# Another order of the opening: feature loads, statistics, masks, the first list and own sums interleaved anew

### What is the reference?

```python
h = jnp.maximum(_layernorm(x), 0.0)                 # x: 5000 x 128, f32
A = adj * (y @ y.T)                                 # adj: 5000 x 5000 of 0 and 1, y: one-hot, 16 classes
A = A / jnp.maximum(jnp.sum(jnp.abs(A), axis=1, keepdims=True), 1e-12)
x = x + 0.9 * (A @ h) + 0.1 * h0
h = jnp.maximum(_layernorm(x), 0.0)
x = x + jax.nn.relu(jnp.concatenate([h, adj @ h], axis=1) @ weight + bias)
```

### What was edited?

Chunk 1 gets the home `slot0`, chunks 2 to 4 the ring. The pieces of features are issued ahead of chunks 1, 2, 3 and 3 (before: 2, 3, 4, 5). On TensorE masks were 14 tiles ahead of sums; now no sum is issued until tile 14's turn, then tiles 0 to 11 are caught up by the turn of tile 17, and from there sums lag by 4 tiles. The making of list 0 is moved behind `sum_own(9)`, in the turn of tile 17; VectorE does `hot_part(0)`, the statistics of pieces 2 and 3 and `finish_list(0)` in one block behind tile 14's mask, and those of pieces 0 and 1 behind tiles 4 and 9. `place_part(1)` moves from the end of the own tiles into the first listed tile. ScalarE's order follows, and GpSimd splits 6 strips (before 7) ahead of the first gathers.

```diff
--- before.py
+++ after.py
@@ -60,16 +60,17 @@
     CHUNK = OWN_TILES
     CHUNKS = TILES // CHUNK
 
-    HOMES = ("keep", "ring0", "ring1", "ring2", "slot0", "slot1", "ring0", "ring1")
+    HOMES = ("keep", "slot0", "ring0", "ring1", "ring2", "slot1", "ring0", "ring1")
     RING = 3
     WARMING = 24
     MASK_ROWS = 96
     Y_ROW = MASK_ROWS - y_t.shape[0]
-    X_AFTER = 2
-    AHEAD = 14
+    X_AFTER = (1, 2, 3, 3)
+    SUMS_FIRST = {13: 0, 14: 1, 15: 2, 16: 4, 17: 12}
+    LIST_AT = 10
     SLOTS = 3
     NODE_SLOTS = 4
-    EARLY_STRIPS = 7
+    EARLY_STRIPS = 6
     GROUPS = TILES // SIDE
     GROUP = SIDE * G
     MASKED = 6
@@ -315,10 +316,11 @@
             def _(sp):
                 sp.dma_start(raw[Y_ROW:MASK_ROWS, SLOTS - 1, :], y_t).then_inc(yt_loaded, 16)
                 for c in range(CHUNKS):
-                    if X_AFTER <= c < X_AFTER + X_PIECES:
-                        tiles = slice((c - X_AFTER) * PIECE, (c - X_AFTER + 1) * PIECE)
-                        sp.dma_start(x_all[:, tiles, :], x_nodes[:, tiles, :]).then_inc(x_loaded[c - X_AFTER], 16)
-                    if c == X_AFTER + X_PIECES:
+                    for k in range(X_PIECES):
+                        if X_AFTER[k] == c:
+                            tiles = slice(k * PIECE, (k + 1) * PIECE)
+                            sp.dma_start(x_all[:, tiles, :], x_nodes[:, tiles, :]).then_inc(x_loaded[k], 16)
+                    if c == HOMES.index("slot1") + 1:
                         sp.dma_start(x1[:, 0:OWN_TILES, :], h0_own).then_inc(h0_loaded, 16)
                     tiles = slice(c * CHUNK, (c + 1) * CHUNK)
                     earlier = [e for e in range(c) if HOMES[e] == HOMES[c]]
@@ -402,17 +404,18 @@
                         make_own_mask(1)
                     nc.tensor.matmul(bank(4 + again % 2).rearrange("p (a n) -> p a n", n=P), zeros16[:, :],
                                      zeros16[:, :].unsqueeze(1).to_broadcast([P, BANK // P, P]), start=True, stop=again < WARMING - 2)
-                for t in range(2 - AHEAD, TILES):
-                    if t + AHEAD < TILES:
-                        make_own_mask(t + AHEAD)
-                    if t + AHEAD == TILES + 2:
-                        place_part(1)
-                    if t + AHEAD == PARTS[0][1] + 2:
+                sums = 0
+                for t in range(2, TILES + 1):
+                    until = TILES if t == TILES else 0 if t < min(SUMS_FIRST) else SUMS_FIRST.get(t, t - 4)
+                    while sums < until:
+                        if sums == LIST_AT:
+                            list_part(0)
+                        sum_own(sums)
+                        sums += 1
+                    if t < TILES:
+                        make_own_mask(t)
+                    if t == PARTS[0][1] + 1:
                         place_part(0)
-                    if t + AHEAD == PARTS[0][1] + 7:
-                        list_part(0)
-                    if t >= 0:
-                        sum_own(t)
 
                 def turn_moving(g):
 
@@ -488,6 +491,8 @@
                         continue
                     g, q = divmod(n, GROUPS)
                     add_up(n)
+                    if g == 0 and q == 4:
+                        place_part(1)
                     if g == 1 and q == 2:
                         list_part(1)
                     if g == 2 and q == 1:
@@ -551,12 +556,22 @@
                                          accum_out=some_own[0:ROWS, c:c + 1], saturate=False).then_inc(own_counted, 1)
 
 
-                for c in range(CHUNKS):
-                    k = c - X_AFTER
-                    if 0 <= k < X_PIECES:
-                        root(k)
-                        for s in range(k * PIECE // SIDE, (k + 1) * PIECE // SIDE):
-                            rectify(s)
+                def rectify_piece(k):
+                    for s in range(k * PIECE // SIDE, (k + 1) * PIECE // SIDE):
+                        rectify(s)
+
+                root(0)
+                rectify_piece(0)
+                count_own(0)
+                root(1)
+                rectify_piece(1)
+                count_own(1)
+                root(2)
+                count_own(2)
+                rectify_piece(2)
+                root(3)
+                rectify_piece(3)
+                for c in range(3, CHUNKS):
                     count_own(c)
 
                 def copy_moving(g):
@@ -735,19 +750,24 @@
                     nc.vector.tensor_copy(index[0:G, at:at + n], listed[0:G, at:at + n]).then_inc(list_ready, 1)
 
                 for t in range(TILES):
-                    c, step = divmod(t, CHUNK)
-                    k = c - X_AFTER
-                    if 0 <= k < X_PIECES and step == 0:
-                        measure(k)
                     mask_own(t)
-                    if 0 <= k < X_PIECES and step == 1:
-                        invert_piece(k)
+                    if t == 4:
+                        measure(0)
+                    if t == 6:
+                        invert_piece(0)
+                    if t == 9:
+                        measure(1)
+                    if t == 11:
+                        invert_piece(1)
                     if t == PARTS[0][1] - 1:
                         need_part(0)
-                    if t == PARTS[0][1] + 2:
+                        measure(2)
                         hot_part(0)
-                    if t == PARTS[0][1] + 7:
+                        invert_piece(2)
+                        measure(3)
                         finish_list(0)
+                    if t == PARTS[0][1] + 1:
+                        invert_piece(3)
                 need_part(1)
 
                 def check(g, i):
```

### What did one profiled run look like?

The page is one execution under the profiler, slowest core; times in us unless marked ns, Lnnn a source line. Parts: engine busy times, 40 slices in busy tenths (PEclk is TensorE's granted clock), DMA queues, the critical chain, the costliest instruction groups (busy, mean ns, idle before and its releaser), DMA issues.

```text
span 254.5 us, 5669 instructions; the slowest of 8 cores (248.8 to 254.5 us)
## 1 busy us (share of the span) xinstructions
PE 196.4 (77%) x2076; PEld 157.3 (62%) x2076; DVE 196.9 (77%) x521; ACT 160.7 (63%) x311; POOL 141.8 (56%) x153
## 2 busy tenths in 40 slices
PE   1974493778988777999777789779699877999830
PEld 0321272656987666788566668658478766887530
DVE  3179989797763999979985988887769897467991
ACT  2251956656932796498676689668579867887200
POOL 7000739389892195578664878777568787310100
PEclk9995577599979999999999999999799999999855
DMA  7999999968999984339999999999899996300010
GB/s 181 328 317 321 304 322 317 342 197 288 237 309 314 315 300 113 108 128 290 300 286 312 289 297 303 315 278 279 287 265 278 321 292 209 116 5 0 0 53 6
DMA packets 8769, 60.59 MB, mean 238 GB/s; under 512 B 1848, under 2 KB 2105, under 8 KB 4020
## 3 DMA queue, kind: packets, MB, share of 16 engines
q0 software_dynamic: 6256, 43.02, 54.6%
q1 hardware_dynamic: 2482, 17.18, 21.1%
HBM read 67.20 MB, written 0.33 MB: 265 GB/s over the span
## 4 chain that ended last, share of the span: by engine, by line
PE 37%; DVE 21%; POOL 17%; DMA 11%; issue 10%; ACT 1%; POOLq 0%; DVEq 0%; ACTq 0%
PE psum L453 12%; DMA x_all<-node_rows,index 11%; PE psum L363 9%; POOL raw L976 6%; PE psum L437 5%; DVE masked_own L689 5%; POOL x_all L985 5%; DVE junk L764 4%; PE psum L352 4%; PE psum L403 3%; POOL x L996 3%; PE psum L461 2%; DVE stats L666 2%; DVE row_hot L718 2%; POOL raw L914 1%
## 5 line engine op out<-in xcount | busy, mean ns | idle before, releaser
L573 ACT ACTIVATE masked<-psum,minus_one 125x448 fp8e4<-125x448 f32 x170 | 98.5, 635 | 15.3 <-PE psum L437 14.7
L453 PE MATMUL psum<-first,masked 125*128 125x257 f16 x680 | 105.2, 277 | 3.7 <-ACT masked L573 3.7
L764 DVE SCALAR_TENSOR_TENSOR junk<-raw 112x1250 fp8e4<-112x1250 f32 x68 | 102.0, 1517 | 3.5 <-ACT junk L550 3.5
L453 PEld LDWEIGHTS psum<-first,masked 125*128 125x128 fp8e4 x680 | 59.3, 99 | 9.5 <-ACT masked L573 4.1
L437 PE MATMUL psum<-moving,raw 128*128 128x112 bf16 (+1 forms) x680 | 61.8, 214 | 1.9 <-ACT ring L623 1.5
L437 PEld LDWEIGHTS psum<-moving,raw 128*128 128x128 bf16 (+1 forms) x680 | 51.7, 102 | 8.7 <-ACT ring L623 2.1
L976 POOL DMA_INDIRECT raw<-adj_rows,half_index x34 | 43.7, 1287 | 19.7 <-issue 14.9
L363 PE MATMUL psum<-first,masked_own 125*128 125x128 f16 (+1 forms) x400 | 32.7, 243 | 3.0 <-POOL first L949 3.0
L985 POOL DMA_INDIRECT x_all<-node_rows,index x17 | 26.9, 1584 | 12.2 <-PE psum L437 10.2
L363 PEld LDWEIGHTS psum<-first,masked_own 125*128 125x128 fp8e4 x400 | 28.8, 111 | 7.2 <-issue 4.9
L352 PE MATMUL psum<-raw 96*128 96x512 bf16 (+1 forms) x80 | 21.4, 360 | 13.8 <-DVE masked_own L689 13.7
(11 more groups left out here) (131 smaller groups left out, 220.1 us busy)
## 6 DMA issues: line engine op xcount, KB each, us to landing
ring<-at_own SPq DMA_DIRECT2D x5, 1562.5 KB, 24.4
raw<-at_own SPq DMA_DIRECT2D x2, 1562.5 KB, 36.8
x_all<-x_nodes SPq DMA_DIRECT2D x4, 640.0 KB, 25.5
at_keep<-at_own SPq DMA_DIRECT2D x1, 1562.5 KB, 9.5
raw<-y_t SPq DMA_DIRECT2D x1, 625.0 KB, 5.5
raw<-adj_rows,half_index POOLq DMA_INDIRECT x34, 10.7
x<-h_own SPq DMA_DIRECT2D x1, 320.0 KB, 38.8
ring<-y_nodes SPq DMA_DIRECT2D x1, 320.0 KB, 11.7
```

Source lines behind the costliest of these rows:

```text
L453: last = nc.tensor.matmul(sum_ps[g % 2][:, 0:SUM], masked[0:ROWS, n % MASKED, b * G:b * G + P], first[0:ROWS, j, :], start=j == 0, stop=j ...
L573: nc.scalar.activation(masked[0:ROWS, n % MASKED, 0:GROUP], bank_of("group", n)[0:ROWS, 0:GROUP], ACT.Relu, bias=minus_one[0:ROWS], satura ...
L764: nc.vector.scalar_tensor_tensor(out=junk[0:G, k % 2 * PART:(k % 2 + 1) * PART], in0=entries, scalar=1.0, in1=entries, op0=ALU.is_equal, o ...
```

### How fast was the old version?

| | before |
|---|---|
| median of 3 runs | 256.9 us (255.76 to 260.59) |
| the profiled execution | 256.25 us, span 254.5 us on its slowest core |
| spans of the 8 cores | 248.8 to 254.5 us |
| PE / DVE / ACT / POOL busy | 77% / 77% / 63% / 56% of the span |
| DMA moved, mean rate | 60.59 MB, 238 GB/s |
| chain that ended last | PE 37%, DVE 21%, POOL 17%, DMA 11%, issue 10% |

### What was expected?

The prediction took the kernel's opening to bound it and forecast that it ends 8 to 10 us earlier; taking 8 us, because gathers crowd the start, gave 256.9 - 8 = 249 us, range 244.5 to 255.5.

### Faster or slower?

The edit cost 1.1% of the run time.

| | before | after |
|---|---|---|
| median of 20 runs | 256.71 us (254.97 to 261.84) | 259.87 us (257.02 to 261.8) |
| ratio to before | | 1.0113, 95% interval 1.0082 to 1.0145 |
| span of the slowest core | 254.5 us | 257.8 us |
| DMA moved | 60.59 MB | 60.59 MB |

What follows compares the result with a forecast made beforehand.

Steps and rivals of the forecast that it cites:

- The debt of sums: Own sums on TensorE behind the last mask, before the first listed group: 8.56 us would shrink to about 2.3 us.
- The walk to the first list: Own tiles up to part 0's list: tile 14 masked near 29 us, list 0 ready near 41.
- The first gather: GpSimd's first request for gathered rows, in the opening: near 43 us instead of 54.
- Chunk 7: Last adj load, once ScalarE has counted chunk 3 near 54 us: lands at 60 to 64, sharing the DMA with gathers.
- What the rest hangs on: Start of the first listed group: all that follows hangs on it, later tiles keeping a pace the change leaves alone.
- That the opening's gain reaches the end: Whole kernel: the opening ends 8 to 10 us earlier, and 8 us of that comes off the kernel's time.
- The strongest way to the other side: TensorE idles from tile 17's list wait, then runs at 1.2 GHz: opening ends at 83, kernel 259 us; slower 0.06.

### Why was the prediction wrong?

I forecast 249 us, 244.5 to 255.5, and faster with 0.71; the measured time is 259.87 us, 1.1% slower than before. The main cause: the own tiles ended later, and by more than the shorter debt of sums gave back. The last own mask starts at 76.7 us as mean of the cores, 9.4 us later than before, and of these only 5.5 are made up between it and the second list, which sets when the gathers of 12 of 17 listed tiles can start. Two steps of the forecast failed and made the own tiles late: the walk to the first list, and the landing of the last chunk of adj (chunk 7). On the slowest core the lateness is 10.2 us. 3.4 were there before any wait for chunk 7 (tile 34 is masked at 66.78 us, before at 63.36); 5.4 come with a wait of 5.46 us for that chunk; and 1.4 because TensorE, which had idled meanwhile, worked at 1.2 GHz (granted clock 0.50; the last masks follow one another by 1.60 us, not 0.86).

- **The debt of sums: right in kind.** I took 8.56 us of sums behind the last mask for the bottleneck and forecast 2.3 in their place, four tiles' worth; the order leaves five, and they took 3.26. With a lag of 14 tiles put back, the changed kernel has a ratio of 1.0341 and not 1.0113, so the lag is worth 5.9 us.

- **The walk to the first list: mis-sized, the first part of the failure.** I had tile 14 masked near 29 us and the list ready near 41. Measured: 33.4 and 47.6, where before the list was ready at 48.1. I had priced statistics of a piece at 3 us, though two of the four had already taken 4.1 and 3.8 before the change, beside GpSimd's splits. Now they took 2.9, 4.9, 5.1 and 4.7, together 5.6 us over my price: three of the four stand beside those splits, and short VectorE operations stretch until a GpSimd operation ends. The two timelines after the change:

```profile
36.29 0.99 DVE L672 TENSOR_TENSOR apart<-apart 125x10 f32<-125x10 f32 x1
37.31 1.21 DVE L673 TENSOR_SCALAR apart<-apart 125x10 f32<-125x10 f32 x1
38.55 0.17 DVE L674 TENSOR_TENSOR variance<-variance,apart 125x10 f32<-125x10 f32 x1
```

```profile
36.13 1.12 POOL L969 TENSOR_TENSOR first<-wide,first 125x512 f16<-125x512 f32 x1
37.21 1.27 POOL L968 TENSOR_TENSOR first<-wide,ones 125x512 f16<-125x512 f32 x1
```

The square that ends at 37.28 ends as the GpSimd operation of 36.13 does (37.25), and the next at 38.52, as that of 37.21 does (38.48); unhindered each takes 0.17. The Trainium skill, "SBUF — State Buffer", section "SBUF: two separate sides", has VectorE operations with two inputs in SBUF, or in a 2-port mode, contend with GpSimd for a shared pair of ports, an exclusive lock that the one that starts first holds for its whole instruction; these ends agree. The statistics alone cost VectorE 17.6 us, against 13.8 before.

- **The first gather: right in direction only.** I forecast 43 instead of 54; it went out at 48.05. It came earlier not by an earlier list but because GpSimd no longer stood behind strips.

- **Chunk 7: the second part of the failure, and on the slowest core the larger.** I forecast the request near 54 and a landing at 60 to 64, 6 to 10 us for a load that shares the DMA. It was asked for at 62.4 and landed at 73.1. Two things add. The count that frees its buffer stands on ScalarE behind the last strips, whose splits stand on GpSimd behind the gathers; as the gathers went out 5 us later than I had them, some 5 of the 8.4 us by which the request was late come from the late list (an estimate; no run moved the list alone). And the gathers, asked for ahead of the chunk, share the DMA with it. Counting chunk 3 earlier moved the request to 54.5, just as I had walked it, but on the slowest core the chunk then took 17.2 us to land, and the ratio only fell to 1.0049. With the gathers moved behind it, it took about 7 us from its request on one core, and no core waited for it; but the DMA idled in 50 to 58 us (61 GB/s), the kernel took 263.34 us, and the last own mask still started 4.4 to 6.5 us later than before on the four cores that met no other wait (0.8 to 2.3 of it from a list that was later still). So a chunk in time would not have given the forecast 8 us in this order. The Trainium skill, "DMA: Bandwidth & Descriptors", section "Queues, rings and completion order", has each DMA engine alternate between its queues packet by packet; a longer load beside gathers agrees with that. Even turns by bytes would only double the time, by my estimate to some 14 us; why it was 17.2 stays open.

- **What the rest hangs on: wrong.** I took the start of the first listed group for the moment that everything behind follows. The runs show the second list in its place. With the placing of part 1 put back, the first listed group starts 1.2 us later than in the change and the second list 2.0 us earlier, and in the profiled executions the mean span is 1.5 us shorter.

- **That the opening's gain reaches the end: right in part.** With VectorE's block moved behind tile 19, chunk 7 asked for ahead of the gathers and the waits about it removed, the kernel took 252.66 us, against 257.44 before the change on the same chip, ratio 0.9819 (0.9732 to 0.9906). The last own mask then starts at 69.1 us, the second list is ready at 96.5, and from there to the end it takes 151.8 us, as before (151.7). So about 4.8 of the forecast 8 us were to be had, but not in the order that the change chose.

- **Not in the sum at all:** placing part 1's nodes was moved into the first listed tile. VectorE needs it for the second list and now waits for it. Put back, it shortens the way from last mask to second list by 1.9 us, and the ratio was 1.0046 (the change: 1.0113).

- **The strongest way to the other side** that I named was TensorE at 1.2 GHz for all tiles behind the block, with 259 us. That number lies near the measured one by luck: TensorE ran at 2.4 GHz from tile 20 on (masks of 0.28, sums of 0.58 us), until the wait for chunk 7.

### What carries over to other kernels?

When loads reuse buffers, follow each load back to the last reader of its buffer through every engine's program order, and price it by what stands in the DMA queues when it is asked for, not by its bytes alone. An operation moved off one engine's wait may land where a neighbour stretches it; price it from rows taken beside that neighbour. Look for the moment from which the rest of the kernel has a fixed length (here the second list, 151.2 to 152.1 us before the end in seven kernels, 153.5 in one, and 155.3 and 156.3 in the two with late gathers) and ask of each edit how far it moves that moment.

### What did the runs show of the hardware that was not expected?

- VectorE operations of 0.17 us on 125x10 elements took up to 1.25 us beside GpSimd's f32 products, each ending as the GpSimd operation did.
- A 1.56 MB load took 17.2 us from its request where gathers of about 3 MB (by the size of their rows) had been asked for 2.4 to 6.3 us ahead of it, 10.6 in the change, where they had been asked for 9.5 us and more ahead, and about 7 with none ahead of it.
- With all gathers of two tiles issued together at 61 to 70 us, VectorE on cores 0 to 3 stood still for 2 to 5 us in both such runs, on cores 4 to 7 not at all. What it waited for stays open.
